# A new first part for a fused graph and mixture-of-experts kernel: how the weights are split, where the logits are read, and the lag of the expert stream

## What was changed

- LAG is 16 and no longer 18; the helper classes lose their loop form, which was not used.
- A raw weight matrix (1 MB) goes by one DMA from ScalarE's queue into the place that the high and low parts of the matrix two further on will take (the last two into `hidden`). No staging place is reused. All W1 come first, then all W2, and the first down product has its own wait for the W2.
- ScalarE writes the high parts in one pass (scaled copy to float16) and no longer scales in place; VectorE writes all low parts with a fused multiply and subtract. GpSimd does none.
- The high part of `rec` and the update of `xin` go from VectorE to ScalarE, with `shift` for the bias and relu.
- The logits of four graphs stand in a PSUM tile of their own, `psl`, and are read once per group; `amax` has two places.
- The list of tiles is made a step or more earlier in each group, tile 0 with the second group, and GpSimd scatters records one step earlier.
- `b2_bc` is loaded at step 4 and waited for by itself.

```diff
-LAG = 18
+LAG = 16
...
+        psl = ctx.enter_context(nc.psum_tensor("psl", [P, GROUP, 2 * E], F32))
...
+        def w_raw(j):
+            if j >= 2 * E - 2:
+                return stage[:, j - (2 * E - 2), :]
+            return w_all[:, (j + 2) % E, 2 * ((j + 2) // E):2 * ((j + 2) // E) + 2, :].bitcast(F32).rearrange("p a c -> p (a c)")
...
         @block.gpsimd
...
-                if st.i % GROUP >= 2:
-                    first = st.i % GROUP * 2 - 4
+                if st.t % GROUP in (1, 2):
+                    first = st.t % GROUP * 2 - 2
...
-                    for k in (2 * st.first, 2 * st.first + 1):
-                        if k in lo_by_pool:
-                            pool.wait_ge(w_hi, k + 1)
-                            pool.tensor_tensor(w_half(k, 1), stage[:, k % 4, :], w_half(k, 0),
-                                               ALU.subtract).then_inc(w_lo_pool, 1)
...
         @block.scalar
...
+            def w_load(j):
+                m, e = j // E, j % E
+                raw = w_raw(j).rearrange("p (c f) -> p c f", c=(DC, FC)[m])
+                act.dma_start(raw, (W1, W2)[m][e].rearrange("(c p) f -> p c f", p=P)).then_inc(w_in[j], 16)
+
+            def w_high(k):
+                j = k // 2
+                act.wait_ge(w_in[j], 16)
+                if j >= 2:
+                    act.wait_ge(w_in[j - 2], 16)
+                    act.wait_ge(w_lo, 2 * (j - 2) + 1)
+                act.activation(w_half(k, 0), w_raw_half(k), ACT.Copy, scale=WS).then_inc(w_hi, 1)
...
             def body(st):
+                if st.t + 3 < 2 * E:
+                    w_load(st.t + 3)
+                if st.at(1, GRAPHS):
+                    two = st.slot(1, 2)
+                    act.wait_ge(amax_done, st.val(0))
+                    act.activation(shift[:, two:two + 1], amax[:, two:two + 1], ACT.Relu, bias=gb_col[:, 0:1],
+                                   scale=1 / (XS * WS)).then_inc(amax_mid, 1)
+                    act.wait_ge(amax_mid, st.val(0))
+                    act.activation(xin[:, st.slot(1, 8), :], xin[:, st.slot(1, 8), :], ACT.Identity,
+                                   bias=shift[:, two:two + 1]).then_inc(init_done, 1)
+                if st.at(-1, GRAPHS):
+                    rec_high(st, -1)
...
-                    for k in (2 * st.first, 2 * st.first + 1):
-                        act.wait_ge(w_in[k % 4], 16 * (k // 4 + 1))
-                        act.activation(stage[:, k % 4, :], stage[:, k % 4, :], ACT.Copy, scale=WS).then_inc(w_scaled, 1)
-                        act.wait_ge(w_scaled, k + 1)
-                        act.activation(w_half(k, 0), stage[:, k % 4, :], ACT.Copy).then_inc(w_hi, 1)
+                if st.t < 2 * E - 1:
+                    w_high(2 * st.t + 2)
+                    w_high(2 * st.t + 3)
...
         @block.vector
...
+            def w_low(k):
+                dve.wait_ge(w_hi, k + 1)
+                dve.scalar_tensor_tensor(w_half(k, 1), w_raw_half(k), WS, w_half(k, 0),
+                                         ALU.mult, ALU.subtract).then_inc(w_lo, 1)
...
-                dve.wait_ge(amax_done, st.val(off, GROUP, GROUP, GROUP))
+                dve.wait_ge(lg_done, st.val(off, GROUP, 1, 1))
+                dve.tensor_reduce(lg[:], psl[:].rearrange("p t (k e) -> p t e k", k=2), AX.X, ALU.add).then_inc(lg_read, 1)
...
-                if nxt:
-                    do_rec_hi(st, -1)
+                if st.t < 2 * E:
+                    w_low(2 * st.t)
                 if st.at(-3, GRAPHS):
                     do_aggr(st, -3)
...
-                if st.reg is None and 1 <= st.first <= 2 * E and 2 * st.first - 1 not in lo_by_pool:
...
+                if nxt:
+                    do_rec_lo(st, -1)
+                if st.t < 2 * E:
+                    w_low(2 * st.t + 1)
...
                 if st.at(0, GRAPHS):
                     dve.wait_ge(gnn_done, st.val(0, plus=1))
-                    dve.tensor_reduce(amax[:, 0:1], ps_gnn, AX.X, ALU.max)
-                    dve.tensor_reduce(lg[:, st.slot(0, GROUP), :], ps_lg.rearrange("p (k e) -> p e k", k=2), AX.X,
-                                      ALU.add).then_inc(amax_done, 1)
-                    dve.wait_ge(amax_done, st.val(0, plus=1))
-                    dve.tensor_scalar(amax[:, 1:2], amax[:, 0:1], gb_col[:, 0:1], 0.0,
-                                      ALU.add, ALU.max).then_inc(amax_mid, 1)
-                    dve.wait_ge(amax_mid, st.val(0, plus=1))
-                    slot = st.slot(0, 8)
-                    dve.scalar_tensor_tensor(xin[:, slot, :], amax[:, 1:2].broadcast_to([P, D]), 1 / (XS * WS),
-                                             xin[:, slot, :], ALU.mult, ALU.add).then_inc(init_done, 1)
+                    two = st.slot(0, 2)
+                    if st.later(0, 2):
+                        dve.wait_ge(init_done, st.val(0, plus=-1))
+                    dve.tensor_reduce(amax[:, two:two + 1], ps_gnn, AX.X, ALU.max).then_inc(amax_done, 1)
...
         @block.tensor
...
-                        pe.wait_ge(w_hi, 4 * E)
-                        pe.wait_ge(w_lo_pool, len(lo_by_pool))
-                        pe.wait_ge(w_lo_dve, 4 * E - len(lo_by_pool))
+                        pe.wait_ge(w_lo, 2 * E)
...
+                    if st.t == off:
+                        pe.wait_ge(w_lo, 4 * E)
```

More of the change, by code:

```diff
@@ L59, with __init__, steps @@
 XS, WS, HS = 2.0**11, 2.0**8, 2.0**6
-LAG = 18
+LAG = 16
 STEPS = NF + LAG + 3
-UNROLL = 8
 class Step:
[L68 to L71, removed]
+    def __init__(self, t):
+        self.t = t
     def at(self, off, limit):
-        a, b = (0 <= t - off < limit for t in (self.first, self.last))
-        assert a == b
-        return a
+        return 0 <= self.t - off < limit
     def later(self, off, n):
-        a, b = (t - off >= n for t in (self.first, self.last))
-        assert a == b
-        return a
+        return self.t - off >= n
     def val(self, off=0, div=1, mult=1, plus=0):
-        base = mult * ((self.first - off) // div) + plus
-        return base if self.reg is None else self.reg * (UNROLL // div * mult) + base
+        return mult * ((self.t - off) // div) + plus
     def slot(self, off, n):
-        return (self.i - off) % n
-def steps(eng, body):
+        return (self.t - off) % n
+def steps(body):
     for t in range(STEPS):
-        body(Step(t % UNROLL, t // UNROLL))
+        body(Step(t))
 def build(nc, x, adj, gnn_b, Wr, br, W1, b1, W2, b2, out):
@@ L188, in build @@
         x_in = [sem(f"x_in{k}") for k in range(4)]
-        w_in = [sem(f"w_in{k}") for k in range(4)]
+        w_in = [sem(f"w_in{j}") for j in range(2 * E)]
+        b2_in = sem("b2_in")
         xta_in = [sem(f"xta_in{k}") for k in range(4)]
@@ L252, in table, with w_raw_half @@
         def table(t, st, off, n=1):
-            return t[0:1, bass.DynSlice(st.val(off), n)] if st.reg is not None else t[0:1, st.val(off):st.val(off) + n]
+            return t[0:1, st.val(off):st.val(off) + n]
         def w_half(k, part):
             half = DC * DFF // 2
[L258 to L265, removed]
-            if k in lo_by_pool:
-                eng.wait_ge(w_lo_pool, by_pool)
-            else:
-                eng.wait_ge(w_lo_dve, k + 1 - by_pool)
+            j = k // 2
+            return w_all[:, j % E, 2 * (j // E) + part, k % 2 * half:(k % 2 + 1) * half]
+        def w_raw(j):
+            if j >= 2 * E - 2:
+                return stage[:, j - (2 * E - 2), :]
+            return w_all[:, (j + 2) % E, 2 * ((j + 2) // E):2 * ((j + 2) // E) + 2, :].bitcast(F32).rearrange("p a c -> p (a c)")
+        def w_raw_half(k):
+            half = DC * DFF // 2
+            return w_raw(k // 2)[:, k % 2 * half:(k % 2 + 1) * half]
         def load_expert(eng, st, off):
@@ L278, in wait_alone, with list_of, fresh @@
             eng.sem_inc(waits_alone[eng.engine], 1)
-        def min_list(st, off):
-            return NG - 1 if st.later(off, GROUP * (NG - 2)) else st.val(off, GROUP, 1, 1)
+        def list_of(i):
+            return 1 if i == 0 else NG if i > GROUP * (NG - 2) else (i - 1) // GROUP + 2
+        def fresh(i):
+            return i == 0 or i % GROUP == 1 and i <= GROUP * (NG - 2) + 1
         @block.sync
@@ L290, in x_load @@
                 t0 = st.val(off)
-                tiles = src[:, bass.DynSlice(t0, 2), :] if st.reg is not None else src[:, t0:t0 + 2, :]
+                tiles = src[:, t0:t0 + 2, :]
                 sp.dma_start(xin[:, 2 * pair:2 * pair + 2, :], tiles).then_inc(x_in[pair], 16)
@@ L327, in body @@
             def body(st):
-                if st.reg is None and st.first < 2 * E:
-                    w_load(2 * st.first)
-                    w_load(2 * st.first + 1)
                 off = LAG - 2
                 if st.at(off, NF):
[L334 to L341, removed]
-                        else:
[L343 to L347, removed]
+                    tile = st.t - off
+                    if fresh(tile):
```

(116 more changed lines are left out.)

96 lines of the change are left out of this document (24 added, 72 removed).

## What the kernel has to compute

```python
# x: (128, 128, 256) f32; W1: (8, 256, 1024), W2: (8, 1024, 256)
A = jnp.einsum('od,bdn->bon', adj, layernorm(x))
C = jnp.einsum('od,bdn->bon', adj, layernorm(x)) + b[None, :, None]
x = x + jnp.max(jax.nn.relu(A[:, :, None, :] + (C - A)[:, :, :, None]), axis=-1)

xf = layernorm(x).reshape(-1, 256)
probs = jax.nn.softmax(xf @ Wr + br, axis=-1)
topk_p, topk_i = jax.lax.top_k(probs, 2)          # capacity 1.25 * N * 2 / 8 for each expert
...
h = gelu(einsum('ecd,edf->ecf', expert_in, W1) + b1[:, None, :])
expert_out = einsum('ecf,efd->ecd', h, W2) + b2[:, None, :]
y = zeros.at[tok].add(expert_out[slot] * w_norm)
x = x + y
```

## The kernel as it stood

| | before |
|---|---|
| time, median of 3 runs | 1651.1 us |
| time of the profiled execution | 1649.76 us |
| its span | 1648.0 us |
| TensorE matmul busy | 1503.6 us (91%) |
| VectorE busy | 1202.8 us (73%) |
| ScalarE busy | 863.7 us (52%) |
| GpSimd busy | 919.2 us (56%) |
| DMA | 180.98 MB, mean 110 GB/s |
| mean granted TensorE clock | 0.998 |

### One profiled run, no edit

One profiled execution on the slowest core, in us unless ns is written; L12 is line 12 of the kernel. 1 busy time (PEld: TensorE's weight loads), 2 busy tenths in 40 slices (PEclk: granted clock), 3 DMA queues, 4 the chain that ended last, 5 costly groups with the idle time before them and its releaser, 6 DMA issues.

```text
span 1648.0 us, 49385 instructions
## 1 busy us (share of the span) xinstructions
PE 1503.6 (91%) x14183; PEld 1323.9 (80%) x14183; DVE 1202.8 (73%) x4194; ACT 863.7 (52%) x1776; POOL 919.2 (56%) x827
## 2 busy tenths in 40 slices
PE   1114999999999999999999999999999999999996
PEld 0003888888888888888888888888888888888885
DVE  6898887787777777778877877777777776433332
ACT  4444555555555555555555555555555555455552
POOL 5776455556556656555555565566565555433333
PEclk9999999999999999999999999999999999999999
DMA  7666566555656565665565565565565655533332
GB/s 229 192 192 172 96 106 108 109 105 115 113 114 109 111 106 112 112 110 113 104 109 110 105 115 113 114 108 112 100 118 112 110 97 107 90 54 54 54 54 26
DMA packets 350724, 180.98 MB, mean 110 GB/s; under 512 B 261840, under 2 KB 340112, under 8 KB 350352
## 3 DMA queue, kind: packets, MB, share of 16 engines
q1 hardware_dynamic: 299312, 107.66, 30.2%
q0 software_dynamic: 51168, 70.16, 25.8%
HBM read 35.96 MB, written 89.61 MB: 76 GB/s over the span
## 4 chain that ended last, share of the span: by engine, by line
PE 90%; DVE 7%; issue 1%; DMA 1%; POOL 0%; SPq 0%; POOLq 0%; ACT 0%; DVEq 0%
PE ps L885 43%; PE psy L984 43%; PE psa L885 3%; DVE xin L869 1%; DVE w_all L830 1%; DVE xs L569 0%; DMA b_bc<-in_L_ffn_b 0%; DVE rec L697 0%; DMA records<-rec,dest 0%; DVE rec L583 0%; DVE s_a L670 0%; DVE amax L861 0%; DVE rec L696 0%; DVE r_W L668 0%; PE pss L927 0%
## 5 line engine op out<-in xcount | busy, mean ns | idle before, releaser
L455 POOL DMA_INDIRECT out<-res,tok x270 | 474.4, 1757 | 591.3 <-DVE res L823 538.8
L516 ACT ACTIVATE h<-ps,b_col 128x256 f32<-128x256 f32 x1080 | 436.0, 473 | 583.7 <-PE ps L885 532.6
L885 PE MATMUL ps<-xt,w_all 128*128 128x256 f16 x6480 | 730.8, 273 | 0.9 <-issue 0.7
L984 PE MATMUL psy<-w_all,hidden 128*128 x6480 | 729.4, 273 | 1.1 <-DVE res L811 1.1
L885 PEld LDWEIGHTS ps<-xt,w_all 128*128 x6480 | 633.1, 98 | 78.3 <-issue 4.3
L984 PEld LDWEIGHTS psy<-w_all,hidden 128*128 128x128 f16 x6480 | 633.1, 98 | 75.3 <-issue 1.3
L841 DVE SCALAR_TENSOR_TENSOR hidden<-h,hidden 128x512 f16<-128x512 f32 x540 | 350.2, 689 | 278.2 <-ACT hidden L531 273.9
L531 ACT ACTIVATE hidden<-h 128x512 f16<-128x512 f32 x540 | 312.3, 637 | 0.0
L434 POOL DMA_INDIRECT records<-rec,dest x256 | 256.7, 1003 | 86.2 <-issue 80.1
L811 DVE SCALAR_TENSOR_TENSOR res<-psy,b_bc 128x512 f32<-128x512 f32 x135 | 93.3, 691 | 76.2 <-PE psy L984 71.0
L428 POOL TENSOR_TENSOR rstd<-var_eps,minus_half 128x1 f32<-128x1 f32 x128 | 87.4, 682 | 10.7
(11 more groups left out here) (118 smaller groups left out, 826.0 us busy)
## 6 DMA issues: line engine op xcount, KB each, us to landing
xin<-in_x SPq DMA_DIRECT2D x64, 256.0 KB
hidden<-in_L_ffn_W SPq DMA_DIRECT2D x32, 512.0 KB, 4.6
out<-xin SPq DMA_DIRECT2D x128, 128.0 KB
out<-res,tok POOLq DMA_INDIRECT x270
records<-rec,dest POOLq DMA_INDIRECT x256, 2.5
records<-pad_rec SPq DMA_DIRECT2D x18, 132.5 KB, 7.2
xt<-records SPq DMA_TRANSPOSE x135
meta<-records SPq DMA_DIRECT2D x135, 9.0 KB
```

The lines of the kernel that those rows point to most:

```text
L455: pool.indirect_dma_start(out=out, out_offset=bass.IndirectOffsetOnAxis(ap=tok[:, st.slot(off, 8), h:h + 1], axis=0), in_=res[:, slot, h, ...
L516: act.activation(h32[:, q % 2, c % 2 * SLOTS:(c % 2 + 1) * SLOTS], ps1[q][:, c % 2 * SLOTS:(c % 2 + 1) * SLOTS], ACT.Gelu, bias=b1_col[:, ...
L885: ins = pe.matmul(psum, a, b, start=n == 0, stop=n == len(parts) - 1)
L984: ins = pe.matmul(psy[:, h, :], hidden[:, slot, k, c * SLOTS + h * P:c * SLOTS + (h + 1) * P], w, start=c == 0 and n == 0 and h == 0, stop ...
```

## Timing with the edit

Change in run time: -1.5%.

The changed kernel takes 1626.38 us (median of 4 runs, 1624.48 to 1626.89) against 1651.21 us before (4 runs): 24.8 us less, a ratio of 0.9847 with a 95% interval of 0.9834 to 0.9861. The profiled executions span 1624.7 and 1648.0 us, 23.3 us apart.

The account below looks back on a forecast made before the run. VectorE was taken to pace the first 150 us, TensorE the stream after. Lag near 15 us plus 15 us less on VectorE gave 30 us off, about 1 us back for two graphs: 1621 us, from 1606 to 1642.

Parts of the forecast that it names:

- The main cause: First 150 us, VectorE: waits on GpSimd's low-part subtractions end, 25 us off; 24 more low halves add 29 us.
- The move to ScalarE: First 150 us: xin update (650 ns) and high half of rec (534 ns) leave VectorE, 16 times 1.18, 19 us off.
- The lag of 16: Pipeline before the expert stream: the shorter lag takes out two steps, near 15 us.
- whatever brings the first tile forward comes off the end: Expert stream from 149.92 us: an earlier first tile shortens the total equally, as long as TensorE's stream stays full.
- near 120 us: Start of the first expert tile, hardly before 105 us, since weights and other loads at 264 GB/s need 102 us.
- The guard against a slower stream: ScalarE stalling TensorE 0.4 us in each of 112 stream steps loses 45 us, ending near 1666 us; slower: 0.08.

## Afterwards

### Why the prediction was off by 5 us and where its terms were wrong

The kernel became 24.8 us faster; 30 us were forecast (1621 us, range 1606 to 1642; measured 1626.4). The main cause was named rightly, but that the total came so near is luck: one term was 22.4 us too small, two were 9.1 and 7.1 us too large, and a loss of some 10 us was not in the sum.

- **The main cause: GpSimd no longer subtracts.** Taking the low parts of the weights from GpSimd and giving them to VectorE, with nothing else changed, makes the old kernel 18.4 us faster (1649.96 to 1631.57 us), three quarters of the whole gain, although it adds 24 instructions of 1.216 us to VectorE, the engine that sets the pace. The forecast had the mechanism, but mis-sized the term: it counted 25 us of waits (half of GpSimd's 53.5 us) against 29 us of new work, a loss of 4 us from this part where 18.4 us were gained. In that run the first up product started 15.9 us earlier with 28 us more of subtractions ahead of it on VectorE (9.7 and 37.6 us), so about 44 us of other time had gone. Nearly all of it stood inside the busy time: without the subtractions VectorE was busy for 117.0 us up to the first up product before (126.7 less 9.7) and for 76.6 us with GpSimd's part moved (114.2 less 37.6), while its idle time fell only from 23.2 to 19.8 us. So some 40 us were waits behind GpSimd's subtractions, three quarters of its 53.5 us where half was counted. A cast of four columns fell from 1643 to 164 ns, the update of xin from 650 to 429 ns and the high half of rec from 534 to 289 ns.
- **The move to ScalarE was forecast at 19 us and is worth 9.9 us.** With these two instructions put back on VectorE the changed kernel takes 1635.07 us. The 19 us came from mean durations with GpSimd's waits in them (650 and 534 ns), so the same waiting was counted twice; 429 and 289 ns over 16 steps would have been 11.5 us.
- **The lag of 16 was forecast at 15 us and is worth 7.9 us.** With a lag of 18 the changed kernel takes 1633.11 us. The forecast took the two steps at 7.5 us each, the pace before; they bring the first tile 12.7 us forward, but the first down product only 5.2 us, which is also what lies between the two profiled executions (spans of 1629.9 and 1624.7 us).
- **The step that failed outright is "whatever brings the first tile forward comes off the end".** It was said to hold as long as the stream stays full, and at its entry the stream did not. The first tile came 34.5 us forward (forecast: near 120 us, measured 115.45 us) and the stream 24.0 us. With the shorter lag, the second tile's records have not landed when the first tile is through: GpSimd issues eight scatters in 13.4 us, SyncE waits for them, and the transpose for the next graph waits behind SyncE. TensorE stands still for about 6 us before that graph's logits, and the second tile starts 15.24 us after the first instead of 7.36 and takes 8.04 us instead of 5.41: 7.9 and 2.6 of the 10.5 us. With the tile's loads moved behind the transpose on SyncE the two starts are 9.12 us apart, and the hole then ends with the landing of the second tile's own rows. The first tile starts later in exchange, so that only some 3 us of the time came back (27.7 us less than before and not 24.8, within the noise).
- **The guard against a slower stream held.** The way in which the kernel could have become slower, ScalarE stalling TensorE in every step, did not come: TensorE is busy 1099.68 of 1100 us in the middle, as before.

The single gains (18.4, 9.9 and 7.9 us, together 36.2 us) are more than the 24.8 us of the whole. Overlap is not all of it, for other parts of the change cost time before any expert tile runs. The changed kernel with the two ScalarE instructions back on VectorE and the old kernel with only the subtractions moved give VectorE nearly the same work; yet the former reaches graph 15's logits at 125.09 us and the latter at 116.21 us, 8.9 us sooner. Of these, 7.0 us are there at graph 1 already (26.45 and 19.45 us). One candidate is the weights: with their loads on ScalarE's queue from the start, DMA moves 299 GB/s between 20 and 40 us in the changed kernel, the second transpose takes 7.41 us to land, and graph 1's logits run at 26.26 us instead of 18.74 us. Another is that GpSimd scatters a step earlier: VectorE waits for `rstd` behind four scatters, 3.6 us in all up to graph 15's logits in the former kernel and not at all in the latter. No run put the loads or the scatters back, so the price of each stays open.

### What to carry to other kernels

Before work is given to GpSimd because it has time, look at what the small instructions on VectorE do meanwhile: a mean of 1.6 us for four columns is a wait, and busy time has it inside, so a duration read there prices neither the instruction nor its move. When a lag or a prologue is shortened, follow the second item through the pipeline as well as the first; the hole moves to whatever that one still waits for. A queue that issues in order carries such a wait to everything behind it, as SyncE did here from 113.0 to 123.8 us.

### What was not expected of the hardware

Less work on an engine may come from more work on it: with 24 more subtractions on VectorE, 29 us of work, the first up product started 15.9 us sooner. TensorE's granted clock stood at 1.00 through the first 115 us of the changed kernel, in which TensorE was busy for about 17 us, and fell to 0.50, the lower of its two levels (1.2 and 2.4 GHz), from about 126 to 136 us, after the first up product and a pause. The second up product took 8.04 us there; where the tile's loads came last and the first gelu ahead, the clock stayed at 1.00 and it took 5.41 us, as in the kernel before. The recorded clock is not the whole account, for the first up product took 7.15 us at a recorded 1.00. A DMA transpose of 128 KB that landed in 2.44 us early in the kernel before took 7.41 us in the changed kernel, while DMA moved 299 GB/s.
